# Cross-attention with a layer norm on eight cores: another order of the first steps and of the end, first samples in tensors of their own

**Trace summary.** How to read it: one execution, slowest core, us unless ns; L and a number is a source line. 1 busy time by engine, 2 the same in 40 slices (tenths; PEclk the granted TensorE clock), 3 DMA queues, 4 the chain that set the end, 5 groups by cost and what they waited for, 6 DMA issues and landing times.

```text
span 117.1 us, 2996 instructions; the slowest of 8 cores (110.7 to 117.1 us)
## 1 busy us (share of the span) xinstructions
PE 101.2 (86%) x1158; PEld 78.4 (67%) x1158; DVE 94.8 (81%) x164; ACT 74.5 (64%) x288; POOL 67.0 (57%) x44
## 2 busy tenths in 40 slices
PE   6949696798658999899899989998998999795891
PEld 6939384785446777667577757776675776484891
DVE  0403458339999999999999999999999999997921
ACT  1300208709789898979888797989798866666000
POOL 1020000087986986799679769967686766658000
PEclk9985559656999999999999999999999999999999
DMA  2873960000000000000000000000000000010010
GB/s 87 77 242 108 320 249 0 0 0 3 0 3 6 0 0 0 6 22 0 0 28 0 3 0 28 0 0 6 22 0 0 22 6 0 0 31 0 0 28 22
DMA packets 2605, 3.86 MB, mean 33 GB/s; under 512 B 416, under 2 KB 1824, under 8 KB 2592
## 3 DMA queue, kind: packets, MB, share of 16 engines
q1 hardware_dynamic: 2016, 3.15, 10.0%
q10 hardware_dynamic: 576, 0.53, 1.5%
HBM read 3.15 MB, written 0.52 MB: 31 GB/s over the span
## 4 chain that ended last, share of the span: by engine, by line
DVE 73%; PE 14%; DMA 6%; ACT 2%; issue 2%; ACTq 0%; DVEq 0%
DVE turned L544 29%; DVE neg_max L515 29%; DVE v L551 9%; DMA wq_sb<-wq 6%; PE score_banks L330 5%; PE acc L351 3%; DVE y L556 2%; DVE recip L521 2%; ACT probs L403 2%; PE shared_banks L227 1%; PE acc L272 1%; PE shared_banks L298 1%; DVE probs L529 1%; PE score_banks L245 1%; ACT t L420 1%
## 5 line engine op out<-in xcount | busy, mean ns | idle before, releaser
L403 ACT ACTIVATE probs<-score_banks,neg_max 128x256 f32<-128x256 f32 x128 | 59.0, 474 | 18.5 <-DVE neg_max L515 18.5
L619 POOL TENSOR_TENSOR probs<-probs,recip 128x1024 f32<-128x1024 f32 x31 | 58.7, 1893 | 18.5 <-DVE recip L521 18.5
L330 PE MATMUL score_banks<-ctx_sb,t 64*128 64x256 f32 x256 | 39.4, 431 | 3.7 <-ACT probs L403 2.6
L515 DVE TENSOR_REDUCE neg_max<-score_banks 128x4 f32<-128x1024 f32 x32 | 38.2, 1195 | 3.6 <-PE score_banks L330 3.6
L351 PE MATMUL acc<-turned,v 128*64 128x128 f32 (+2 forms) x640 | 36.2, 262 | 4.6 <-DVE turned L544 4.6
L351 PEld LDWEIGHTS acc<-turned,v 128*64 128x64 f32 x640 | 29.7, 137 | 14.1 <-DVE turned L544 10.1
L544 DVE STREAM_TRANSPOSE turned<-probs 128x1024 f32<-128x1024 f32 x31 | 37.7, 1217 | 0.0
L330 PEld LDWEIGHTS score_banks<-ctx_sb,t 64*128 64x128 f32 x256 | 25.0, 203 | 11.9 <-issue 9.0
L403 ACT ACTIVATION_READ_ACCUMULATOR probs<-score_banks,neg_max 128x1 f32 x128 | 26.2, 204 | 0.0
L420 ACT ACTIVATE t<-shared_banks,d_col 128x256 f32<-128x256 f32 x30 | 12.7, 486 | 7.6 <-PE shared_banks L298 7.6
L605 POOL TENSOR_TENSOR rstd<-variance,minus_half 128x2 f32<-128x2 f32 (+1 forms) x2 | 2.1, 1026 | 22.2 <-DVE variance L463 22.2
(11 more groups left out here) (39 smaller groups left out, 24.3 us busy)
## 6 DMA issues: line engine op xcount, KB each, us to landing
x_sb<-x SPq DMA_DIRECT2D x1, 768.0 KB, 7.0
ctx_sb<-ctx SPq DMA_DIRECT2D x1, 768.0 KB, 8.2
out<-y SPq DMA_DIRECT2D x8, 64.0 KB, 1.6
x_res_sb<-x_res SPq DMA_DIRECT2D x1, 384.0 KB, 4.6
x_sb<-x SPq DMA_DIRECT2D x1, 256.0 KB, 6.5
ctx_sb<-ctx SPq DMA_DIRECT2D x1, 256.0 KB, 6.9
wvo_sb<-wvo ACTq DMA_DIRECT2D x1, 256.0 KB, 7.0
wk_sb<-wk ACTq DMA_DIRECT2D x1, 128.0 KB, 2.9
```

Of the source, the lines that this page charges most:

```text
L330: mm = pe.matmul(score_banks[k % SCORE_SLOTS][:, o, K * half:K * half + K], t[r:r + C, s, BLOCKS * half + j, :, :], ctx_sb[r:r + C, s, :], ...
L403: ins = act.activation(probs[:, k % PROB_SLOTS, o, half, :], score_banks[k % SCORE_SLOTS][:, o, K * half:K * half + K], ACT.Exp, bias=neg_ ...
L515: dve.tensor_reduce(neg_max[:, k, :], score_banks[k % SCORE_SLOTS][:, :, :].rearrange("r o (t k) -> r (o t) k", t=2), AX.X, ALU.max, negat ...
L619: pool.tensor_tensor(rows, rows, recip[:, k, :].unsqueeze(2).broadcast_to([P, 4, K]), ALU.mult).then_inc(probs_ready, 1)
```

**Old kernel.**

| what | value |
|---|---|
| time, median of 3 (lowest to highest) | 119.22 us (118.74 to 119.51) |
| profiled execution: its time; span of the slowest core (6) | 119.2 us; 117.1 us |
| busy: PE, DVE, ACT, POOL | 86%, 81%, 64%, 57% of the span |
| chain that ended last | DVE 73%, PE 14%, DMA 6% |
| exponentials (L403) x128 | 59.0 us, 474 ns each |
| division on GpSimd (L619) x31 | 58.7 us, 1893 ns each |
| maxima on VectorE (L515) x32 | 38.2 us, 1195 ns each |
| turn of the probabilities (L544) x31 | 37.7 us, 1217 ns each |
| query copies on ScalarE (L420) x30 | 12.7 us, 486 ns each |
| root for samples 2 to 7 on GpSimd (L605) | 1.33 us, at 23.84 |
| weights Wq: issue, landing on core 6 | 1.16 us, 7.88 us |

**Task.**

```python
mu, var = mean(input, (channels, positions)), var(input, (channels, positions))
xn = (input - mu) * rsqrt(var + 1e-5) * gamma + beta
q = Wq @ xn + bq                       # (512, 256), 8 heads
k, v = split(Wkv @ context + bkv)      # (512, 256) each
att = softmax(q^T k * 64**-0.5)        # per head, 256 x 256
out = input + Wo @ (v att^T) + bo      # (64, 256)
```

**Modification.**

- TensorE: the means and the spreads of samples 2 to 7 come directly after the first two score steps; the joined output weights are made in step 0 and the output bias in step 1. One more filler matmul ahead of the weight products.
- VectorE: the statistics of samples 2 to 7 are taken in one go before the first maxima; the copy of query item 2 moves here from ScalarE; `u`, the factors of samples 2 to 7 and the output bias are handled in steps 0 and 1. Two `tensor_scalar` forms become `scalar_tensor_tensor`.
- Steps 2 and 3 exchange their query and value products.
- DRAM: `x_res`, `x` and `ctx` are each passed as two tensors, samples 0 and 1, and the rest.
- End: the last exponentials are signalled by head parity `o`; the last two steps are divided (the last one only), turned and mixed by parity. The mix of the last two steps is one pair of 64-column passes.

```diff
-KEEP_BUSY = {"mean": 9, "variance": 2, "weights": 1, "xhat": 3}
+KEEP_BUSY = {"mean": 9, "variance": 2, "weights": 2, "xhat": 3}
 def query_item(i):
+    i = {2: 1, 3: 2}.get(i, i)
 def value_item(i):
+    i = {2: 3, 3: 2}.get(i, i)
...
-            sync.dma_start(x_res_sb[:, first, :], x_res[:, first, :]).then_inc(x_res_first_loaded, 16)
-            sync.dma_start(x_sb[:, first, :], x[:, first, :]).then_inc(x_first_loaded, 16)
-            sync.dma_start(ctx_sb[:, first, :], ctx[:, first, :]).then_inc(ctx_first_loaded, 16)
+            sync.dma_start(x_res_sb[:, first, :], x_res_first).then_inc(x_res_first_loaded, 16)
+            sync.dma_start(x_sb[:, first, :], x_first).then_inc(x_first_loaded, 16)
+            sync.dma_start(ctx_sb[:, first, :], ctx_first).then_inc(ctx_first_loaded, 16)
...
 # TensorE, output_value_products
-                wait_query_copied(pe, 1)
+                pe.wait_ge(variance_ready, len(NORMS))
 # output_biases
-                pe.wait_ge(mean_ready, 2)
+                pe.wait_ge(u_ready, 1)
 # sum_means, samples 2 to 7
-                    pe.wait_ge(u_ready, 1)
+                    wait_query_copied(pe, 1)
 # mix
-                pe.wait_ge(turned_ready, BLOCKS * s + steps.stop)
-                if steps.start == BLOCKS - 1 and parts[-1] == 3:
-                    pe.wait_ge(turned_ready, STEPS + 1)
+                if s == B - 1 and steps.stop == BLOCKS:
+                    pe.wait_ge(halves_turned, 2 + 2 * (parts[-1] // 2))
+                else:
+                    pe.wait_ge(turned_ready, BLOCKS * s + steps.stop)
...
             scores(1)
+            sum_means(rest)
             project_queries(2)
-            output_value_products()
-            sum_means(rest)
-            output_biases()
             sum_spreads(*NORMS[1])
             for i in range(STEPS + 1):
                 if i + 2 < STEPS:
                     scores(i + 2)
+                if i == 0:
+                    output_value_products()
...
+                if i == 1:
+                    output_biases()
...
-                    mix(B - 1, slice(BLOCKS // 2, BLOCKS - 1), [0, 1, 2, 3])
-                    mix(B - 1, slice(BLOCKS - 1, BLOCKS), [0, 1])
-                    mix(B - 1, slice(BLOCKS - 1, BLOCKS), [2, 3])
+                    mix(B - 1, slice(BLOCKS // 2, BLOCKS), [0, 1])
+                    mix(B - 1, slice(BLOCKS // 2, BLOCKS), [2, 3])
 # ScalarE
             exponentials(0)
-            copy_queries(2)
 # VectorE
-            def divide_last():
-                k = STEPS - 1
-                dve.wait_ge(recip_ready, k + 1)
-                for o in range(2):
-                    for half in range(2):
-                        row, g = probs[:, k % PROB_SLOTS, o, half, :], 2 * o + half
-                        dve.tensor_scalar(row, row, recip[:, k, g:g + 1], None, ALU.mult).then_inc(last_probs_ready, 1)
+            def divide_last(o):
+                k = STEPS - 1
+                dve.wait_ge(last_exp_ready, o + 1)
+                dve.reciprocal(recip[:, k, 2 * o:2 * o + 2], denom[:, k, 2 * o:2 * o + 2]).then_inc(last_recip_ready, 1)
+                dve.wait_ge(last_recip_ready, o + 1)
+                rows = probs[:, k % PROB_SLOTS, o, :, :]
+                dve.tensor_tensor(rows, rows, recip[:, k, 2 * o:2 * o + 2].unsqueeze(2).broadcast_to([P, 2, K]), ALU.mult
+                                  ).then_inc(last_probs_ready, 1)
+            def turn_half(k, o):
+                s, j = divmod(k, BLOCKS)
+                if k < STEPS - 1:
+                    dve.wait_ge(probs_ready, k + 1)
+                else:
+                    dve.wait_ge(last_probs_ready, o + 1)
+                dve.transpose(turned[:, s % 2, o, :, :, j, :].rearrange("r b h q -> r h b q"),
+                              probs[:, k % PROB_SLOTS, o, :, :].rearrange("r h (b k) -> r h b k", k=QB)
+                              ).then_inc(halves_turned, 1)
...
-            copy_second_queries()
+            copy_queries(1)
             dve.wait_ge(x_res_rest_loaded, 16)
-            channel_moments(slice(PAIR, B - 2))
+            channel_moments(rest)
+            join_moments(rest)
             row_max(0)
+            channel_spread(*NORMS[1])
             row_max(1)
-            channel_moments(slice(B - 2, B))
-            join_moments(rest)
-            copy_output_value()
-            channel_spread(*NORMS[1])
-            output_bias()
+            sample_variance(*NORMS[1])
             for i in range(STEPS + 1):
-                if i < STEPS:
+                if i < STEPS - 1:
                     reciprocal(i)
-                    if i == STEPS - 1:
-                        divide_last()
                 if i == 0:
-                    sample_variance(*NORMS[1])
-                if 1 <= i <= STEPS:
+                    copy_queries(2)
+                if 1 <= i < STEPS - 1:
                     turn(i - 1)
                 if i + 2 < STEPS:
                     row_max(i + 2)
                 if i == 0:
+                    copy_output_value()
+                if i == 1:
                     join_factor(*NORMS[1])
                     normalise(1, range(PAIR, FIRST_NORMALISED))
+                    output_bias()
...
+            for o in range(2):
+                divide_last(o)
+                turn_half(STEPS - 1, o)
+                turn_half(STEPS - 2, o)
+            result(B - 2)
             result(B - 1)
```

More of the change, by code:

```diff
@@ L86, with build @@
         SHARED_ORDER.append(("value", value_item(_i)))
-def build(nc, x, ctx, x_res, wq, wk, wvo, vectors, out):
+def build(nc, x_res_first, x_first, ctx_first, x_res_rest, x_rest, ctx_rest, wq, wk, wvo, vectors, out):
     stack = ExitStack()
@@ L178, in build @@
         scored, max_ready, exp_ready = sem("scored"), sem("max_ready"), sem("exp_ready")
-        recip_ready, probs_ready, last_probs_ready = sem("recip_ready"), sem("probs_ready"), sem("last_probs_ready")
+        last_exp_ready, halves_turned = sem("last_exp_ready"), sem("halves_turned")
+        recip_ready, last_recip_ready = sem("recip_ready"), sem("last_recip_ready")
+        probs_ready, last_probs_ready = sem("probs_ready"), sem("last_probs_ready")
         turned_ready, mixed = sem("turned_ready"), sem("mixed")
@@ L186, in wait_query_copied @@
         def wait_query_copied(eng, n):
-            if n == 1:
-                eng.wait_ge(t_second_copied, 1)
+            if n in (1, 2):
+                eng.wait_ge(t_second_copied, n)
             else:
-                eng.wait_ge(t_copied, n if n > 1 else 1)
+                eng.wait_ge(t_copied, max(n - 1, 1))
         def wait_shared_free(eng, item):
@@ L210, in store @@
                 sync.dma_start(out[:, s, :], y[:, s, :]).then_inc(stored, 16)
-            sync.dma_start(x_res_sb[:, first, :], x_res[:, first, :]).then_inc(x_res_first_loaded, 16)
-            sync.dma_start(x_sb[:, first, :], x[:, first, :]).then_inc(x_first_loaded, 16)
-            sync.dma_start(ctx_sb[:, first, :], ctx[:, first, :]).then_inc(ctx_first_loaded, 16)
+            sync.dma_start(x_res_sb[:, first, :], x_res_first).then_inc(x_res_first_loaded, 16)
+            sync.dma_start(x_sb[:, first, :], x_first).then_inc(x_first_loaded, 16)
+            sync.dma_start(ctx_sb[:, first, :], ctx_first).then_inc(ctx_first_loaded, 16)
             sync.wait_ge(wqk_loaded, 2 * 16)
-            sync.dma_start(x_res_sb[:, rest, :], x_res[:, rest, :]).then_inc(x_res_rest_loaded, 16)
-            sync.dma_start(x_sb[:, rest, :], x[:, rest, :]).then_inc(x_rest_loaded, 16)
-            sync.dma_start(ctx_sb[:, rest, :], ctx[:, rest, :]).then_inc(ctx_rest_loaded, 16)
+            sync.dma_start(x_res_sb[:, rest, :], x_res_rest).then_inc(x_res_rest_loaded, 16)
+            sync.dma_start(x_sb[:, rest, :], x_rest).then_inc(x_rest_loaded, 16)
+            sync.dma_start(ctx_sb[:, rest, :], ctx_rest).then_inc(ctx_rest_loaded, 16)
             for s in range(B):
@@ L400, in exponentials @@
                 for o in range(2):
+                    if k == STEPS - 1 and o == 1:
+                        ins.then_inc(last_exp_ready, 1)
                     for half in range(2):
@@ L405, in exponentials @@
                                              bias=neg_max[:, k, g:g + 1], accum_out=denom[:, k, g:g + 1])
-                ins.then_inc(exp_ready, 1)
+                if k < STEPS - 1:
+                    ins.then_inc(exp_ready, 1)
+                else:
+                    ins.then_inc(last_exp_ready, 1)
             def copy_query_key():
@@ L467, in join_factor @@
                 dve.wait_ge(rstd_ready, n + 1)
-                dve.tensor_scalar(factor[:, samples], rstd[:, samples], vec[:, GAMMA:GAMMA + 1], SCALE, ALU.mult, ALU.mult
-                                  ).then_inc(factor_ready, 1)
+                dve.scalar_tensor_tensor(out=factor[:, samples], in0=rstd[:, samples], scalar=SCALE,
+                                         in1=vec[:, GAMMA:GAMMA + 1].broadcast_to([P, samples.stop - samples.start]),
```

(35 more changed lines are left out.)

**Estimate beforehand.** VectorE was taken to run almost without a gap after 27.6 us, about 2.3 us a step, so only start and end could gain: 119.2 - 2.9 - 1.9 = 114.4, say 114.3 us, range 108.8 to 116.2.

**Outcome.** The edit saved 4.0% of the run time.

| kernel | time, median | ratio to the kernel before (95% interval) |
|---|---|---|
| before | 118.98 us | |
| with the change | 114.2 us | 0.9598 (0.9531 to 0.9666) |

A forecast was written before the change was run, and what follows sets the result against it.

The forecast's parts named there:

- the loads move the same bytes and rows of the same length, so I take the dip to stay on some core: Input loads at the start: some core still falls to half clock as core 6 did, so no gain is counted.
- the other case: Start: contiguous loads and the added filler matmul spare every core core 6's 5.8 us; time 109 us, chance about 0.35.
- The start's order, -2.9 us: Start, slowest core: third scores near 20.0, first turn at 23.8, 3.8 us earlier; about 0.9 comes back, net -2.9.
- 0.9 given back: VectorE at the start: a query copy (0.88 us) from ScalarE and work put off past the first turn cost about 0.9.
- its way to a slower kernel: TensorE idles awaiting the first exponentials; a further half-clock stretch on the slowest core adds 5.8 us, giving 120.2.
- The end, -1.9 us: End: 128 matmuls of 32 columns (3.92 us) become 64 of 64 (2.4 us); last addition from 114.63 to near 112.7.
- VectorE's four half turns and two divisions should be through by about 111.5: End: this VectorE work runs beside TensorE's last matmuls, which take 2.4 us from about 110.3.

**Why the prediction hit the time and missed the cause.**

The forecast was 114.3 us, the time is 114.2. That is luck: the sum gave 2.9 us to the new order of the start, which adds nothing measurable once the loads are mended, and 0.7 us too much to the end, and it put at nothing the loads, which are worth 3.3 us alone.

**The main cause is the loads, and the prediction had put it aside.** With only the new tensors in DRAM and the second filler matmul (a product whose result nobody reads) the kernel took 115.82 us (ratio 0.9721), 3.3 of the 4.8 us. Before, the weight Wq landed 6.7 to 6.9 us after its issue on one core of each pair, TensorE stood idle for 0.9 to 1.6 us, and its granted clock then went to half; in the profiled execution this held for four of eight cores, and those four had spans of 115.4 to 117.1 us against 110.7 to 111.3 for the rest. With the new tensors Wq landed within 6.1 us on nearly all cores (one had 6.5, and that one still fell early), and the slowest span fell to 113.0 to 114.5 us, with the whole change to 111.5 to 112.3. With the old tensors put back into the whole change the landings were 6.6 to 7.0 us again on one core of each pair and the time 115.74 us, 1.5 more. There the half clock did not follow every wait: the two cores that waited longest, 1.84 and 1.71 us, kept full clock to 17.6 us and still had spans of 112.8 and 112.4 us, against 108.6 to 109.2 on the four cores with an early Wq. So late loads cost time with and without the half clock behind them, and the two costs were not parted. Nor was the new layout run without the second filler: with the old tensors the filler shows no gain, with the new ones its share of the 3.3 us is open.

**The step that failed** is "the loads move the same bytes and rows of the same length, so I take the dip to stay on some core", which gave a chance of only 0.35 to the other case, and by which the sum has no term for the loads. The half clock near 9 us did stay on one core, but the loads were not unchanged. Bytes and row lengths are the same indeed, but not the distance of the rows in DRAM: two samples of `x` or `ctx` were rows of 2 KB that lay 8 KB apart, and the pair of cores 6 and 7 moved 249 GB/s from 3 to 5 us; laid end to end it moved 383 (the other three pairs 309 to 362, then 357 to 423). The new tensors also lie at other places in DRAM, and no run parts that from the distance of the rows. The price of the prediction's other case, 109 us if every core were spared the half clock, was not reached either: of the seven cores read only one kept the early stretch, but on five a stretch at half clock somewhere from 11 to 22 us stayed, and the one core without any (core 3) had a span of 107.7 us, near what 109 us would need, where the others had 109.5 and more.

**The start's order, -2.9 us, was rightly worked out for a core that no longer ends last.** The prediction took the slowest core before, one with late weights and early half clock: first turn of the probabilities from 27.6 to 23.8 us, 0.9 given back. With the new order alone such a core had its first turn at 24.34, gave back 0.9 and was 2.4 us better; the kernel took 117.18 us (ratio 0.9836, 2.0 us). On top of the new loads and end it is worth nothing that can be measured on the slowest core: 114.12 us without the new order (0.9575), 114.2 with it (0.9598), although the mean span of the eight cores is 1.2 us shorter with it (110.0 against 111.2). The first turn still comes earlier there (21.98 us in the old order and 19.79 in the new one, on core 5 of either), but from it to the last addition the old order takes 85.8 us (and so on all eight cores) and the new one 87.7. Of these 1.9 us, 0.8 is work put off past the first turn: the second turn follows 3.75 us after the first instead of 2.92. The rest, 1.1 us, is a further stretch at half clock near 30 us, which cores 0, 5 and 7 show in the new order and no core in the old one with the new loads; core 2 of the new order, without it, needs 86.6 us. The prediction had named such a further stretch as its way to a slower kernel, at 5.8 us; it came, at 1.1. Why TensorE's clock falls there was not tested, and the traces of so few executions do not tell how this spreads over the slowest cores.

**The end, -1.9 us, was too large by 0.7.** The new end alone gave 117.75 us (ratio 0.990), 1.2 us, and in the traces the way from the last maximum to the last addition fell from 9.75 to 8.5 us. The term that was mis-sized is "VectorE's four half turns and two divisions should be through by about 111.5": with the new end alone, on a core whose last maximum began at the same 104.9 us, they were through at 112.2, and TensorE waited 0.94 us for them. VectorE's first division by parity took 1.31 us and the second 0.69, since the first fell into GpSimd's division of the step before, and was over 0.56 us after that one ended. With GpSimd's division of that step left out of the whole change both took 0.69 us, and the way from the last maximum to the last addition was 7.87 us instead of 8.48, so that this alone is 0.6 of the missing 0.7. The Trainium skill says under "SBUF — State Buffer", section "SBUF: two separate sides", that VectorE with two inputs in SBUF and GpSimd share a port pair as an exclusive lock; by that rule, the trace agrees, at 1.31 against 0.69 us.

**The sum.** The three parts by themselves give 3.3, 2.0 and 1.2 us, 6.5 together, and the whole is 4.8. The loads and the order mend the same core, and whichever comes second finds another core at the end: the order is worth 2.0 us alone and nothing behind the loads, the loads 3.3 us alone (with the second filler) and 1.5 behind the order and the end.

**What to carry to other kernels.**

When the metric is the slowest of eight cores, cost a change on every kind of core that the list of spans shows, and ask which kind ends last once the worst one is mended: gains that mend the same core do not add. Before a load is called unchanged because its bytes and rows are, look at how its rows lie in DRAM and at when the same load lands on the other core of the pair. Work moved onto VectorE with two inputs in SBUF is to be priced with GpSimd at work beside it.

**What the runs showed of the hardware.**

- One core of each pair lost the race for the first loads in every trace with the old tensors: Wq after 6.6 to 7.1 us there and 4.7 to 5.7 on the partner, in four kernels. The Trainium skill says under "HBM Reference", section "Specifications (TRN2)", that the two cores of a pair share the bandwidth of one memory domain; the traces agree in so far as one core of each pair was slow while the other was not, but at 249 GB/s for both the pair was far from a limit, as it moved 383 with the rows laid end to end. Why the loads from the larger tensors, with rows 8 KB apart, are slower was not tested.
- A wait of TensorE of 0.9 to 1.0 us near 7 us was followed by a stretch at half clock (cores 0 and 3 before, from about 10 to 17 us), but the length of the wait does not decide it: with the whole change on the old tensors, core 1 waited 1.84 us at the same place and kept full clock to 17.6 us. Core 5 before fell at about 17.5 us without such a wait, after it had been busy for 2.07 of the 3 us from 12 on and 1.78 of the 3 us from 15 on. Before, the four cores with the early stretch had spans 4 to 6 us longer than the four without.
